# Twelve expert rows in flight instead of eight, and results read back, added and stored in eight pieces on two queues

## The chip, the cores and the metric

The kernel runs on one core of a Trainium2 chip. The metric is the device time of one execution in microseconds; of a kernel it is the median of its runs. A second number is the span of one profiled execution, from its first to its last recorded instruction.

## What is computed

An audio tower of one layer. Windows of 48 samples (stride 24) of 4 signals are projected to 128 features and put through a norm clamp (`_L0_tok_ref`), which gives 4 x 832 tokens. Attention with Fourier filters follows, and then a mixture of experts, where the change lies:

```python
    def _L0_ffn_ref(x, W_router, W1, b1, W2, b2):
        x_flat = x.reshape(B * T, C)
        probs = jax.nn.softmax(x_flat @ W_router, axis=-1)
        topk_p, topk_i = jax.lax.top_k(probs, TOP_K)
        topk_p = topk_p / topk_p.sum(axis=-1, keepdims=True)
        combine = (jax.nn.one_hot(topk_i, E, dtype=x_flat.dtype) * topk_p[..., None]).sum(axis=1)
        out = jnp.zeros_like(x_flat)
        for e in range(E):
            h = jax.nn.relu(x_flat @ W1[e] + b1[e])
            y = h @ W2[e] + b2[e]
            out = out + combine[:, e:e + 1] * y
        return out.reshape(B, T, C)
    h = _L0_tok_ref(...)
    h = h + _L0_attn_ref(_layernorm(h, axis=-1), ...)
    h = h + _L0_ffn_ref(_layernorm(h, axis=-1), ...)
```

## The kernel before

It is written engine by engine: each engine has one list of instructions, and semaphores order them. Four stages follow each other: tokens, queries and values; attention with routing, 28 tiles of 128 tokens; dispatch; the experts; and a tail that brings the results home.

**Dispatch.** Each token's normalised row (two f16 halves in the place of 128 floats), with its gate and its number, is scattered twice, once for each of its two experts, into a table `xbuf` in DRAM that is sorted by expert (POOL, indirect DMAs, L400).

**Experts.** The table is worked off in NS = 59 steps of 128 rows. A step n goes through the engines so:

- SP, `load_rows(n)`: reads the step's row number from a table (L278), waits until the slot is free (`yb_free[n % RING]`, L280) and loads 128 rows into `xin[:, n % RING]` (L284). RING is 8.
- PE, `turn(n)`: waits for the load, two transposes (L1144). DVE, `take_rows(n)` (L939), copies them to SBUF.
- PE, `up(n)`: works out in registers which expert's weights it needs, 12 matmuls (L975 to L977). ACT, `high(n)` (L557), and DVE, `low(n)` (L944), make two f16 halves of the result.
- PE, `down(n)`: 13 matmuls (L1178, L1183 to L1185). ACT, `weigh(n)` (L562), multiplies by the gate into `yb[:, n % RING]`.
- POOL, `give_back(n)` (L422): scatters the 128 rows of `yb` into `ybuf` in DRAM, by the numbers in `xin`. When it has landed, `yb_free[n % RING]` rises and the slot is free.

PE's order is `turn(n+3)`, `up(n+2)`, `down(n)` for each n, so `turn` runs three steps ahead of `down`.

**Tail.** `ybuf` holds two rows for each token. When all stores have landed, SP loads the four signals one after another into `yin[b]`, buffers of the attention that are free by now (`prob`, `probT`, `yTh`, `yTl`): 128 x 6 x 1 KB, the first 768 tokens, and then the 64 last tokens by a transfer of their own (L294, L296). DVE adds the two rows to `h`, for each signal four adds of 128x768 and 64x128 (L964), with a `drain` after each pair. SP stores `h` signal by signal, again as two transfers (L304, L306), after `out_ready`. Of the results' transfers all are in SP's queue; ACT's queue is not used there.

Of the kernel before, what the change touches and what calls it, by code (L numbers as in the profile page):

```python
# [17 lines left out]
ALU = mybir.AluOpType  # L18
# [3 lines left out]
P = 128  # L22
B, L = 4, 20000
SEG, STRIDE = 48, 24
N = (L - SEG) // STRIDE + 1
T = -(-N // P)
LAST = N - (T - 1) * P
# [12 lines left out]
DUMMY = E * R  # L40
ROW = P + 2
NS = (2 * B * N + E * (S - 1)) // S
RING = 8
HR = 3
ACT_TILES = 3
PACK = 8
# [11 lines left out]
def build(nc, x, wb, scale1, tables, filters, wr, wr0, w1, w10, w2, b2, out):  # L58
    ctx = ExitStack()
    with ctx:  # L60
        def sb(name, shape, dt=F32):
            return ctx.enter_context(nc.sbuf_tensor(name, shape, dt))

        def sem(name):
            return ctx.enter_context(nc.semaphore(name))
# [48 lines left out]
        h = sb("h", [P, NT, P])  # L114
        zmv = sb("zmv", [P, NT, 2])
        bst = sb("bst", [P, T, 6])
        f, frs, nmf = (sb(n, [P, NT]) for n in ("f", "frs", "nmf"))
# [19 lines left out]
        def halves(row):  # L137
# [30 lines left out]

        xin = sb("xin", [P, RING, ROW])
        xeT = sb("xeT", [P, HR, 2 * S], F16)  # L170
        yb = sb("yb", [P, RING, P])

# [5 lines left out]
        yin = [buf.rearrange("p (t k d) -> p t k d", t=T, k=2) for buf in (  # L178
            prob[:].rearrange("p a c -> p (a c)"), probT[:].rearrange("p a c -> p (a c)"),
            yTh[:].bitcast(F32), yTl[:].bitcast(F32))]  # L180

        xbuf = nc.dram_tensor("xbuf", [DUMMY + S, ROW], F32, kind="Internal").ap()
        ybuf = nc.dram_tensor("ybuf", [2 * B * N, P], F32, kind="Internal").ap()

# [26 lines left out]
        dup_ready = [sem(f"dup_ready{g}") for g in range(NGR)]  # L211

        xin_ready = [sem(f"xin_ready{r}") for r in range(RING)]
        (xe_mm, xe_ready, h_mm, huh_ready, hul_ready, e_mm, y_ready, out_ready) = map(sem, (
            "xe_mm", "xe_ready", "h_mm", "huh_ready", "hul_ready", "e_mm", "y_ready", "out_ready"))
        yin_ready = [sem(f"yin_ready{b}") for b in range(B)]

        yb_free = [sem(f"yb_free{r}") for r in range(RING)]

# [4 lines left out]
        def route_steps(t):  # L224

            first = [g for g, (_, z) in enumerate(GROUPS) if z + TAIL == t]
            second = [g for g, (_, z) in enumerate(GROUPS) if z + TAIL + 1 == t]
            return first, second
# [8 lines left out]
        def store_pad(eng, row0):  # L237

            eng.dma_start(xbuf[row0, :], pad_row[:]).then_inc(pads_stored, 16)

        block = ctx.enter_context(nc.Block())

        @block.sync
        def _(sp):

            for b in range(B):
                sp.dma_start(seg[:, b, 0:T - 1, 0:SEG],
                             bass.AP(tensor=x.tensor, offset=b * L,
                                     ap=[[STRIDE, P], [STRIDE * P, T - 1], [1, SEG]])).then_inc(ld_seg[b], 16)
                if b == 0:  # L250
                    sp.wait_ge(ones_seg, 1)
                sp.dma_start(seg[0:LAST, b, T - 1, 0:SEG],
                             bass.AP(tensor=x.tensor, offset=b * L + STRIDE * P * (T - 1),
                                     ap=[[STRIDE, LAST], [1, SEG]])).then_inc(ld_seg[b], 16)
            for dst, src in ((wr_sb, wr), (wr0_sb, wr0), (b2_sb, b2)):
                sp.dma_start(dst[:], src).then_inc(ld_small, 16)
            sp.dma_start(wall[:, 2 + E:2 + 2 * E, :], w2.rearrange("p (k c) -> p k c", c=WC)).then_inc(ld_w2, 16)
            sp.dma_start(wall[:, 2:2 + E, :], w1.rearrange("p (k c) -> p k c", c=WC)).then_inc(ld_w1, 16)
            sp.dma_start(rowB[:].rearrange("p t c -> p (t c)")[:, 0:(E - 1) * WC], w10[:, 0:(E - 1) * WC])\
                .then_inc(ld_w10, 16)  # L260
            sp.dma_start(w10_sb[E - 1], w10[:, (E - 1) * WC:E * WC]).then_inc(ld_w10, 16)

            sp.wait_ge(pad_const, 1)
            store_pad(sp, slice(DUMMY, DUMMY + S))

            sp.wait_ge(w1_ready, E)
            for g, (a, z) in enumerate(GROUPS):
                sp.wait_ge(x2l_ready, z)
                sp.dma_start(rowB[:, a:z, 0:P], rowA[:, a:z, 0:P]).then_inc(dup_ready[g], 16)
            sp.wait_ge(cnt_ready, 1)  # L270
            for e in range(E // 2):
                row = sp.value_load(tab_pad[0:1, e:e + 1], min_val=0, max_val=DUMMY - S)
                store_pad(sp, bass.ds(row, S))


            def load_rows(n):

                row = sp.value_load(tab_row[0:1, n:n + 1], min_val=0, max_val=DUMMY)  # L278
                if n >= RING:
                    sp.wait_ge(yb_free[n % RING], 16 * (n // RING))  # L280
                if n == 0:
                    sp.wait_ge(pads_stored, 16 * (E + 1))
                    sp.wait_ge(dispatched, 16 * 2 * NT)
                sp.dma_start(xin[:, n % RING, :], xbuf[bass.ds(row, S), :]).then_inc(xin_ready[n % RING], 16)  # L284

            sp.wait_ge(table_ready, 1)
            for n in range(NS):
                load_rows(n)


            def load_results(b):
                src = ybuf[2 * N * b:2 * N * (b + 1), :].rearrange("(n k) d -> n (k d)", k=2)
                dst = yin[b].rearrange("p i k d -> p i (k d)")
                sp.dma_start(dst[:, 0:T - 1, :], src[0:N - LAST, :].rearrange("(i p) d -> p i d", p=P))\  # L294
                    .then_inc(yin_ready[b], 16)
                sp.dma_start(dst[0:LAST, T - 1, :], src[N - LAST:N, :]).then_inc(yin_ready[b], 16)  # L296

            for r in range(RING):
                sp.wait_ge(yb_free[r], 16 * len(range(r, NS, RING)))
            for b in range(B):  # L300
                load_results(b)
            for b in range(B):
                sp.wait_ge(out_ready, b + 1)
                sp.dma_start(out[b, 0:N - LAST, :].rearrange("(i p) d -> p i d", p=P),  # L304
                             h[:, b * T:b * T + T - 1, :]).then_inc(st_out, 16)
                sp.dma_start(out[b, N - LAST:N, :], h[0:LAST, b * T + T - 1, :]).then_inc(st_out, 16)  # L306
            sp.wait_ge(st_out, 32 * B)

        @block.gpsimd
        def _(pool):  # L310
# [120 lines left out]
        def _(act):  # L431
# [81 lines left out]
            for t in range(NSTEP):  # L513
# [23 lines left out]
                k = t - W_SPLIT0  # L537
                if 0 <= k < NCH:
# [4 lines left out]
                    c = C_1 if k < E else C_2  # L543
# [5 lines left out]
            for e in range(E // 2, E):  # L549
                row = act.value_load(tab_pad[0:1, e:e + 1], min_val=0, max_val=DUMMY - S)  # L550
                store_pad(act, bass.ds(row, S))


            def high(n):

                act.wait_ge(h_mm, n + 1)
                nc.scalar.activation(huh[:, n % HR, :], ps[:, n % 4, :], ACT.Relu).then_inc(huh_ready, 1)  # L557

            def weigh(n):

                act.wait_ge(e_mm, n + 1)
                nc.scalar.activation(yb[:, n % RING, :], ps[:, 6 + n % 2, 0:P], ACT.Copy,  # L562
                                     scale=xin[:, n % RING, P:P + 1]).then_inc(y_ready, 1)
# [3 lines left out]
            for n in range(NS):  # L567
                if n + 2 < NS:
                    high(n + 2)
                weigh(n)  # L570

        @block.vector
        def _(dve):
            own = nc.vector
# [197 lines left out]
            for t in range(NSTEP):  # L772
# [15 lines left out]
                for g in second:  # L788
                    a, z = GROUPS[g]
                    n = z - a  # L790
# [6 lines left out]
                done = dve.drain()  # L797
# [91 lines left out]
                k = t - W_SPLIT0 - 1  # L889
                if 0 <= k < NCH:  # L890
                    c = C_1 if k < E else C_2
# [63 lines left out]
                if n + 2 < NS:  # L955
                    low(n + 2)

            for b in range(B):
                dve.wait_ge(yin_ready[b], 32)
                parts = ((slice(0, P), slice(0, T - 1)), (slice(0, LAST), slice(T - 1, T)))  # L960
                for k in range(2):
                    for p_, i_ in parts:
                        hb = h[p_, b * T + i_.start:b * T + i_.stop, :]
                        own.tensor_tensor(hb, hb, yin[b][p_, i_, k, :], ALU.add)  # L964
                    dve.drain()
                dve.drain().then_inc(out_ready, 1)

        @block.tensor
        def _(pe):
# [280 lines left out]
```

## Time and profile before

| | us |
|---|---|
| median of 3 runs | 354.02 (353.35 to 355.17) |
| the profiled execution | 350.89 |
| its span | 349.0 |
| PE busy in it | 244.5 (70%) |
| DVE busy | 222.2 (64%) |
| ACT busy | 165.2 (47%) |
| POOL busy | 164.4 (47%) |
| `xin<-xbuf` and `ybuf<-yb,xin` in the chain that ended last | 6% and 7% of the span |
| HBM read, written | 14.57 MB, 9.63 MB |

The shares of busy time are averages over stages with different limits, so each stage is to be read for itself. The expert steps go from about 219 to 329 us of the span, the tail from there to its end.

### The profile page before, as it was taken

The page shows a single profiled execution, that of the slowest core. Times are in us where ns is not written, and L with a number is a line of the kernel's source. Part 1 is how long each engine was busy: PE and PEld are TensorE (multiplying, and loading weights), DVE is VectorE, ACT ScalarE, POOL GpSimd, SP SyncE. Part 2 cuts the span into 40 slices and gives each one's busy share as a digit, 9 for nine tenths or more (in the row PEclk, how much of TensorE's full clock was granted, in tenths as well). Part 3 has the DMA queues.
Part 4 walks back from the last instruction along what each step waited for, and adds up shares of the span by engine and source line. Part 5 has one row for each costly group of instructions (what it writes and reads, how often), then busy time and mean ns, then how long its engine had stood idle before and what let it go on. Part 6 is the DMA issues. An engine that isn't in the chain of part 4 may idle for free.

```text
span 349.0 us, 8417 instructions
## 1 busy us (share of the span) xinstructions
PE 244.5 (70%) x2763; PEld 212.1 (61%) x2763; DVE 222.2 (64%) x840; ACT 165.2 (47%) x349; POOL 164.4 (47%) x205
## 2 busy tenths in 40 slices
PE   4931149599999399999986200699989899989300
PEld 3831126388887387877775100598879888979200
DVE  4677576579984689899998770254445555545155
ACT  3431128456666267777875200165556555546200
POOL 0130466941110088647768775055555565546500
PEclk9955567999999789999999555599999999999855
DMA  6970000000010002101112232222222223222099
GB/s 136 389 307 0 1 0 0 10 0 3 1 32 23 2 31 78 46 26 61 56 43 73 62 94 61 48 70 76 75 70 78 71 79 80 74 68 68 20 315 266
DMA packets 29121, 26.12 MB, mean 75 GB/s; under 512 B 7697, under 2 KB 26694, under 8 KB 28696
## 3 DMA queue, kind: packets, MB, share of 16 engines
q1 hardware_dynamic: 24336, 18.16, 17.4%
q0 software_dynamic: 3680, 6.88, 6.1%
q10 hardware_dynamic: 1064, 0.56, 0.6%
q8 instruction: 23, 0.38, 0.5%
q14 instruction: 18, 0.15, 0.1%
HBM read 14.57 MB, written 9.63 MB: 69 GB/s over the span
## 4 chain that ended last, share of the span: by engine, by line
PE 25%; issue 19%; DMA 17%; DVE 16%; POOL 14%; ACT 3%; SPq 2%; DVEq 2%; POOLq 0%
POOL xbuf L400 8%; DMA ybuf<-yb,xin 7%; DMA xin<-xbuf 6%; PE ps L1128 5%; PE ps L975 4%; PE ps L976 3%; PE ps L977 3%; POOL ybuf L422 3%; DVE nmax L752 2%; PE ps L1082 2%; DMA yTh<-ybuf 2%; POOL rstd L407 2%; DVE wall L893 1%; PE ps L1185 1%; PE ps L1183 1%
## 5 line engine op out<-in xcount | busy, mean ns | idle before, releaser
L422 POOL DMA_INDIRECT ybuf<-yb,xin x59 | 57.9, 981 | 54.9 <-ACT yb L562 34.1
L944 DVE SCALAR_TENSOR_TENSOR xTl<-ps,xTh 128x512 f16<-128x512 f32 x59 | 40.8, 691 | 47.2 <-ACT xTh L557 46.3
L557 ACT ACTIVATE xTh<-ps 128x512 f16<-128x512 f32 x59 | 35.2, 597 | 58.6 <-PE ps L977 57.3
L1128 PE MATMUL ps<-v,probT 128*128 128x128 f32 x392 | 52.3, 286 | 4.3 <-DVE h L820 3.9
L1128 PEld LDWEIGHTS ps<-v,probT 128*128 128x128 f32 x392 | 47.3, 196 | 6.9 <-DVE h L820 4.9
L975 PE MATMUL ps<-xeT,wall 128*128 128x128 f16 x236 | 44.3, 225 | 2.8 <-issue 0.7
L977 PE MATMUL ps<-xeT,wall 128*128 128x128 f16 x236 | 44.2, 224 | 0.0
L976 PE MATMUL ps<-xeT,wall 128*128 128x128 f16 x236 | 44.2, 224 | 0.0
L1183 PE MATMUL ps<-wall,xTh 128*128 x236 | 42.9, 220 | 0.0
L1184 PE MATMUL ps<-wall,xTl 128*128 x236 | 42.8, 220 | 0.0
L1185 PE MATMUL ps<-wall,xTh 128*128 x236 | 42.8, 220 | 0.0
L508 ACT ACTIVATE prob<-ps,nbias,inv_s 128x832 f32<-128x832 f32 x28 | 29.3, 1046 | 19.3 <-DVE h L820 15.5
L407 POOL TENSOR_TENSOR rstd<-veps,mhalf_c 128x1 f32<-128x1 f32 x28 | 16.7, 596 | 45.1 <-DVE veps L840 37.9
L526 ACT COPY probT<-ps 128x896 f32<-128x896 f32 x28 | 25.4, 906 | 23.4 <-PE ps L1082 22.9
L400 POOL DMA_INDIRECT xbuf<-rowA,slot x28 | 29.0, 1037 | 9.8 <-issue 7.6
L400 POOL DMA_INDIRECT xbuf<-rowB,slot x28 | 27.7, 989 | 7.9 <-issue 7.9
L1144 PE MATMUL ps<-identh,xin 128*128 128x128 f16 x118 | 16.9, 226 | 20.5 <-DMA xin<-xbuf 20.4
L752 DVE TENSOR_REDUCE nmax<-ps 128x1 f32<-128x832 f32 x28 | 28.5, 1017 | 3.5 <-PE ps L977 3.3
L1082 PE MATMUL ps<-tab,prob 128*128 128x128 f32 x196 | 26.8, 278 | 1.6 <-ACT prob L508 1.6
L975 PEld LDWEIGHTS ps<-xeT,wall 128*128 x236 | 23.5, 100 | 6.5 <-issue 6.2
L562 ACT ACTIVATE yb<-ps,xin 128x128 f32<-128x128 f32 x59 | 21.7, 367 | 8.5 <-PE ps L1185 1.3
L939 DVE COPY xeT<-ps 128x256 f16<-128x256 f16 x59 | 16.6, 282 | 14.0 <-PE ps L1144 13.8
(217 smaller groups left out, 640.7 us busy)
## 6 DMA issues: line engine op xcount, KB each, us to landing
wall<-in_w SPq DMA_DIRECT2D x2, 2048.0 KB, 10.1
xin<-xbuf SPq DMA_DIRECT2D x59, 65.0 KB
rowB<-in_w SPq DMA_DIRECT2D x1, 1792.0 KB, 16.2
out<-h SPq DMA_DIRECT2D x4, 384.0 KB, 3.9
ybuf<-yb,xin POOLq DMA_INDIRECT x59
rowB<-rowA SPq DMA_DIRECT2D x4, 192.0 KB, 2.5
prob<-ybuf SPq DMA_DIRECT2D x1, 768.0 KB, 4.9
probT<-ybuf SPq DMA_DIRECT2D x1, 768.0 KB, 6.4
```

Of the source, the lines that this page charges most:

```text
L400: pool.indirect_dma_start(xbuf, bass.IndirectOffsetOnAxis(ap=slot[0:v, k, t:t + 1], axis=0), rows[k][0:v, t, :], None, bounds_check=DUMMY ...
L422: pool.indirect_dma_start(ybuf, bass.IndirectOffsetOnAxis(ap=xin[:, n % RING, ROW - 1:ROW].bitcast(I32), axis=0), yb[:, n % RING, :], None ...
L557: nc.scalar.activation(huh[:, n % HR, :], ps[:, n % 4, :], ACT.Relu).then_inc(huh_ready, 1)
L752: own.tensor_reduce(nmax[:, u:u + 1], ps[:, 2 * u:2 * u + 2, 0:KH], mybir.AxisListType.XY, ALU.max)
L944: own.scalar_tensor_tensor(hul[:, n % HR, :], ps[:, n % 4, :], 0.0, huh[:, n % HR, :], ALU.max, ALU.subtract).then_inc(hul_ready, 1)
L975: mm(out_ap, lh, rh, start=True, stop=False)
L976: mm(out_ap, lh, rl, start=False, stop=False)
L977: return mm(out_ap, ll, rh, start=False, stop=True)
L1128: last = mm(ps[:, 6, 0:P], probT[:, u, i * P:(i + 1) * P], v32[:, b * T + i, :], start=(i == 0), stop=(i == T - 1))
L1183: mm(y, huh[:, n % HR, hid], whi, start=False, stop=False)
L1184: mm(y, hul[:, n % HR, hid], whi, start=False, stop=False)
L1185: last = mm(y, huh[:, n % HR, hid], wlo, start=False, stop=(c == HC - 1))
```

## The change

RING becomes 12, so that `xin`, `yb` and the semaphores `xin_ready` and `yb_free` have twelve slots. The tail is written anew in `results(eng, side)`, which SP calls with side 0 and ACT with side 1. The first 768 tokens of each signal are cut in two pieces of three tiles of 128 tokens, eight pieces in all, first the front halves of the four signals and then the back halves; the even ones are SP's, the odd ones ACT's. The 4 x 64 last tokens go together in one transfer, loaded by ACT into `xin` (which is free by then) and stored by SP. DVE adds the last tokens first (two adds of 64x512) and then piece after piece (two adds of 128x384 each, with one drain between them).

```diff
-RING = 8
+RING = 12
+        y_last = xin[:].rearrange("p r d -> p (r d)")[0:LAST, 0:B * 2 * P].rearrange("p (b c) -> p b c", b=B)
+        h_last = h[:].rearrange("p (b t) d -> p b t d", b=B)[0:LAST, :, T - 1, :]
+        PIECES = [(b, 3 * q) for q in range(2) for b in range(B)]
+        yin_ready = [sem(f"yin_ready{i}") for i in range(len(PIECES) + 1)]
+        sum_ready, last_ready = sem("sum_ready"), sem("last_ready")
+        def results(eng, side):
+            for r in range(RING):
+                eng.wait_ge(yb_free[r], 16 * len(range(r, NS, RING)))
+            y = ybuf.rearrange("(b n k) d -> b n (k d)", b=B, k=2)
+            mine = [i for i in range(len(PIECES)) if i % 2 == side]
+            if side:
+                eng.dma_start(y_last, y[:, N - LAST:N, :].rearrange("b p d -> p b d")).then_inc(yin_ready[-1], 16)
+            for i in mine:
+                b, t = PIECES[i]
+                eng.dma_start(yin[b].rearrange("p i k d -> p i (k d)")[:, t:t + 3, :],
+                              y[b, t * P:(t + 3) * P, :].rearrange("(i p) d -> p i d", p=P)).then_inc(yin_ready[i], 16)
+            if not side:
+                eng.wait_ge(last_ready, 1)
+                eng.dma_start(out[:, N - LAST:N, :].rearrange("b p d -> p b d"), h_last).then_inc(st_out, 16)
+            for i in mine:
+                b, t = PIECES[i]
+                eng.wait_ge(sum_ready, i + 1)
+                eng.dma_start(out[b, t * P:(t + 3) * P, :].rearrange("(i p) d -> p i d", p=P),
+                              h[:, b * T + t:b * T + t + 3, :]).then_inc(st_out, 16)
+            eng.wait_ge(st_out, 16 * (len(PIECES) + 1))
...
-            for b in range(B):
-                load_results(b)
...
+            results(sp, 0)
...
+            results(act, 1)
...
-            for b in range(B):
-                dve.wait_ge(yin_ready[b], 32)
-                parts = ((slice(0, P), slice(0, T - 1)), (slice(0, LAST), slice(T - 1, T)))
-                for k in range(2):
-                    for p_, i_ in parts:
-                        hb = h[p_, b * T + i_.start:b * T + i_.stop, :]
-                        own.tensor_tensor(hb, hb, yin[b][p_, i_, k, :], ALU.add)
-                    dve.drain()
-                dve.drain().then_inc(out_ready, 1)
+            dve.wait_ge(yin_ready[-1], 16)
+            for k in range(2):
+                own.tensor_tensor(h_last, h_last, y_last.rearrange("p b (k d) -> p b k d", k=2)[:, :, k, :], ALU.add)
+                done = dve.drain()
+            done.then_inc(last_ready, 1)
+            for i, (b, t) in enumerate(PIECES):
+                dve.wait_ge(yin_ready[i], 16)
+                hb = h[:, b * T + t:b * T + t + 3, :]
+                own.tensor_tensor(hb, hb, yin[b][:, t:t + 3, 0, :], ALU.add)
+                dve.drain()
+                own.tensor_tensor(hb, hb, yin[b][:, t:t + 3, 1, :], ALU.add).then_inc(sum_ready, 1)
```

## Rows read from the trace of the kernel before

**Rows 1.** The page's slices (40 equal ones, tenths busy), PE.

```profile
PE   4931149599999399999986200699989899989300
```

**Rows 2.** Windows: stretch, length; busy and count of PE, PEld, DVE, ACT, POOL; clock, DMA, GB/s.

```profile
236.00:327.00 91.00, 82.98 (x1384) 77.17 (x1381) 45.57 (x100) 49.77 (x104) 51.37 (x53) 1.00 0.27 72
...
331.10:332.50 1.40, 0.00 (x0) 0.00 (x0) 0.00 (x0) 0.00 (x0) 0.00 (x0) 0.50 0.50 106
332.50:342.00 9.50, 0.00 (x0) 0.00 (x0) 6.06 (x11) 0.00 (x0) 0.00 (x0) 0.50 1.09 341
342.00:345.80 3.80, 0.00 (x0) 0.00 (x0) 3.15 (x6) 0.00 (x0) 0.00 (x0) 0.50 1.14 338
346.40:348.00 1.60, 0.00 (x0) 0.00 (x0) 0.00 (x0) 0.00 (x0) 0.00 (x0) 0.50 1.01 264
```

**Rows 3.** Timeline of POOL, expert steps: start, duration, what, idle before it.

```profile
228.62 0.99 POOL L422 DMA_INDIRECT ybuf<-yb,xin  x1 [12.49 <-ACT yb L562]
...
246.86 0.98 POOL L422 DMA_INDIRECT ybuf<-yb,xin  x1 [0.53 <-issue]
248.37 0.98 POOL L422 DMA_INDIRECT ybuf<-yb,xin  x1 [0.53 <-issue]
250.70 0.98 POOL L422 DMA_INDIRECT ybuf<-yb,xin  x1 [1.35 <-ACT yb L562]
...
323.93 0.98 POOL L422 DMA_INDIRECT ybuf<-yb,xin  x1 [0.53 <-issue]
...
326.61 0.98 POOL L422 DMA_INDIRECT ybuf<-yb,xin  x1 [0.30 <-issue]
327.90 0.98 POOL L422 DMA_INDIRECT ybuf<-yb,xin  x1 [0.30 <-issue]
```

**Rows 4.** Waits in the window 225 to 349, or SP's from 215: total, times, longest.

```profile
PEld ps L975 <- issue: 6.0, 19, 0.4
PEld ps L1144 <- DMA xin<-xbuf: 5.9, 11, 0.8
...
SPq L284 <- DMA ybuf<-yb,xin: 33.6, 26, 3.1
```

**Rows 5.** The chain that ended last, one trip through a slot: start, duration, what.

```profile
302.16 0.38 ACT yb L562
...
303.30 3.53 DMA ybuf<-yb,xin
306.99 2.67 DMA xin<-xbuf
309.71 0.28 PE ps L1144 x2
```

**Rows 6.** Timeline of the weight loads, behind that trip.

```profile
310.13 0.10 PEld L975 LDWEIGHTS ps<-xeT,wall 128*128 x1 [0.32 <-issue]
```

**Rows 7.** Timeline of the tail, SP's queue and DVE.

```profile
330.12 0.39 SPq L294 DMA_DIRECT2D prob<-ybuf  x1
...
335.36 2.39 DVE L964 TENSOR_TENSOR h<-h,prob 128x768 f32<-128x768 f32 x4 [10.57 <-DMA prob<-ybuf]
...
343.01 2.38 DVE L964 TENSOR_TENSOR h<-h,yTl 128x768 f32<-128x768 f32 x4 [0.17 <-DMA yTl<-ybuf]
...
345.50 0.37 SPq L304 DMA_DIRECT2D out<-h  x1
```

**Rows 8.** DMA queues in the window 328 to 349: packets, MB, share.

```profile
q1 hardware_dynamic: 6912, 5.11, 81.4%
```

**Rows 9.** Groups of DVE instructions by form: busy, mean ns of one, idle before.

```profile
L964 DVE TENSOR_TENSOR h<-h,prob 128x768 f32<-128x768 f32 x2 | 1.9, 959 | 10.7 <-DMA prob<-ybuf 10.6
...
L908 DVE TENSOR_TENSOR past<-cum,stepno 128x512 f32<-128x512 f32 x1 | 0.7, 692 | 0.1
...
L964 DVE TENSOR_TENSOR h<-h,probT 64x128 f32<-64x128 f32 x2 | 0.6, 276 | 0.0
```

**Rows 10.** The chain in the last batch of adds.

```profile
343.97 0.19 DVEq L965
344.17 0.07 issue
```

More of the change, by code:

```diff
@@ L213, in build @@
         xin_ready = [sem(f"xin_ready{r}") for r in range(RING)]
-        (xe_mm, xe_ready, h_mm, huh_ready, hul_ready, e_mm, y_ready, out_ready) = map(sem, (
-            "xe_mm", "xe_ready", "h_mm", "huh_ready", "hul_ready", "e_mm", "y_ready", "out_ready"))
-        yin_ready = [sem(f"yin_ready{b}") for b in range(B)]
+        (xe_mm, xe_ready, h_mm, huh_ready, hul_ready, e_mm, y_ready) = map(sem, (
+            "xe_mm", "xe_ready", "h_mm", "huh_ready", "hul_ready", "e_mm", "y_ready"))
+        PIECES = [(b, 3 * q) for q in range(2) for b in range(B)]
+        yin_ready = [sem(f"yin_ready{i}") for i in range(len(PIECES) + 1)]
+        sum_ready, last_ready = sem("sum_ready"), sem("last_ready")
         yb_free = [sem(f"yb_free{r}") for r in range(RING)]
@@ L288, in _ @@
                 load_rows(n)
[L291 to L299, printed above, removed]
-            for b in range(B):
-                load_results(b)
-            for b in range(B):
[L303 to L307, printed above, removed]
+            results(sp, 0)
         @block.gpsimd
@@ L956, in _ @@
                     low(n + 2)
-            for b in range(B):
-                dve.wait_ge(yin_ready[b], 32)
-                parts = ((slice(0, P), slice(0, T - 1)), (slice(0, LAST), slice(T - 1, T)))
-                for k in range(2):
-                    for p_, i_ in parts:
-                        hb = h[p_, b * T + i_.start:b * T + i_.stop, :]
-                        own.tensor_tensor(hb, hb, yin[b][p_, i_, k, :], ALU.add)
-                    dve.drain()
-                dve.drain().then_inc(out_ready, 1)
+            dve.wait_ge(yin_ready[-1], 16)
[9 more added lines that the diff above has]
+                own.tensor_tensor(hb, hb, yin[b][:, t:t + 3, 1, :], ALU.add).then_inc(sum_ready, 1)
         @block.tensor
```

## Prediction

> **What bounds the kernel now.** I read the slices first: PE is busy in eight or nine tenths from slice 27 on, the expert stage, and not at all in the last two slices, where only DMA works [rows 1]. Then the windows. From 236 to 327 us TensorE has its full granted clock (1.00, that is 2.4 GHz) and DVE and ACT are busy half of the time; after 331 us nothing runs but DMA at about 340 GB/s and DVE's adds [rows 2]. So two stretches matter, the 59 expert steps and the tail.
>
> In the expert steps I take POOL's `give_back` as the clock of a step, because it follows each step once. Undisturbed steps come 1.51 us apart (246.86, 248.37); then one comes at 250.70, 2.33 us later [rows 3]. From step 0 at 228.62 to step 55 at 323.93 are 55 intervals in 95.31 us; at 1.505 us they would be 82.8. So 12.5 us are stalls. The last three intervals take 3.97 us together and the last 1.29 [rows 3]: POOL can go faster than 1.505 and isn't what sets it. PE is: a step is 27 matmuls (2 in `turn`, 12 in `up`, 13 in `down`), which makes 0.056 us each.
>
> Who makes the stalls: in the table of waits TensorE's weight loads waited 5.9 us for `xin<-xbuf` at L1144 (`turn`) and 6.0 us for "issue" at L975 (`up`), and SP's queue waited 33.6 us at L284 for `ybuf<-yb,xin`, 26 times [rows 4]. SP cannot load step n+8 before the results of step n have left the slot. One trip in the chain of waits: ACT's `weigh` at 302.16, POOL's store at 303.30, landed 3.53 us later, load landed, `turn` at 309.71 [rows 5]. That is 7.55 us, the longest that I found. `turn(n+8)` stands four steps behind `down(n)` on PE, so it is wanted after 4 x 1.505 = 6.0 us. The trip is too long by up to 1.5 us. The second half of the price comes behind it: right after that `turn`, at 310.13, PE has stood another 0.32 us at L975 [rows 6], because its sequencer sat in the wait and now works out the weight addresses with no matmul queued to hide them. This is the same loss under another name: in runs of undisturbed steps there is no such gap.
>
> **RING from 8 to 12.** It removes work from nobody and adds four slots. Now `turn(n+12)` is wanted eight steps behind `down(n)`, 12.0 us. The longest trip is 7.55 us, so 4.5 us are left over. Every wait of L284 for a store is then over before PE needs the data, and both kinds of PE idle time go. What is late next is PE itself at 1.505 us a step; POOL's 1.29 is below it [rows 3]. Gain 12.5 us. The ends: no step can be shorter than 1.505, so not more than 12.5; if only the waits that PE shows for the load went and the "issue" gaps belonged to the sequencer, about 6. I take the upper end, since undisturbed steps have no such gap: 1.51 us is what their 27 matmuls take [rows 3]. The four further loads at the start are issued while PE works on steps 0 to 3, and cost nothing: `turn(0)` to `turn(3)` wait for loads 0 to 3, which are issued as before. The final waits of SP on twelve semaphores instead of eight cost nothing either, since all but the last are long set.
>
> **The tail, before.** The first result load is issued at 330.12 [rows 7]. DMA moves 106 GB/s from 331.1 to 332.5 (0.15 MB) and 341 GB/s until 342.0: with the 3.41 MB of results that gives 332.5 + 3.26 / 0.341 = 342.05. Stores follow at 338 GB/s until 345.8, then a hole, then the last batch at 264 GB/s from 346.4 to 348.0 [rows 2]. The span ends at 349.0. The hole is the last adds: DVE starts the fourth batch at 343.01 and is done after 2.38 us, and the store issued at 345.50 flows 0.9 us later and has landed after 1.0 more [rows 7].
>
> **The tail, after.** The bytes are the same, 5.11 MB [rows 8], in packets of the same size. Two queues issue together; I let them share the engines equally, which this trace cannot show as it has one queue there. `y_last` (0.26 MB on ACT's queue) has landed when twice that has flowed: 332.5 + (0.52 - 0.15) / 0.341 = 333.6, and 0.8 us for landing (the first batch's 0.85 MB had flowed by 334.56 and DVE began at 335.36) gives 334.4. DVE's two adds of 64x512 cost at most what 128x512 does, 0.69 each, and 0.07 between them [rows 9, 10]: 335.9. An add of 128x384 lies between 64x128 at 276 ns and 128x768 at 959 ns [rows 9]: 0.55 us. A piece is two of them and 0.07, that is 1.17 us, and eight are 9.4: 345.3. Before, DVE had 10.2 us of work (four batches, 2.38 us and a gap of 0.17 each), so finer pieces don't shorten DVE's work, and it starts only 1 us sooner. Is a piece late? The last load has flowed at 342.05, plus 0.4 us for stores that slip in between on the other queue, plus 0.8: 343.3, while DVE wants it at 344.1. So DVE is the bound after 334.4, not the loads. The last store is issued at 345.4, flows at 346.3, is 0.20 MB at 264 GB/s or 0.75, and lands 1.0 later: 348.0. DMA alone gives the same: 342.05 + 1.70 / 0.338 = 347.1, and 1.0 for landing, 348.1. So 0.9 us are won in the tail.
>
> Its ends: were the slow 1.4 us at the start halved by two queues, DMA alone would end at 347.4, and the tail would win 1.6 if DVE kept up. Were a drain's 0.19 [rows 10] paid on top in each of the eight pieces, 1.5 in all, it would lose 0.6. I take the middle, 0.9, since the terms on which it rests are measured rows. ACT has nothing else to do in the tail, so its waits for sums hold up nobody; SP waits for `last_ready` before the sums, and that comes at 336, six microseconds before any store could flow behind the loads in its queue.
>
> The Trainium skill (DMA: Bandwidth & Descriptors, the measured bandwidth) says to batch DMAs to 1 MiB or more, and gives 341 GB/s for 1 MB and 138 for 64 KB. That speaks against cutting results in pieces of 384 KB. Here the trace disagrees for transfers queued behind each other: batches of 768 KB with one of 64 KB after each flow at 341 GB/s throughout [rows 2]. By the page's rule the tail would be longer; I carry it as a rival, priced from rows.
>
> **The sum.** 12.5 + 0.9 = 13.4. The profiled execution took 350.89 us with a span of 349.0: the span goes to 335.6, the execution to 337.5. The median of the runs is 354.02, 3.1 above the profiled one, and I subtract from it: 340.6. Own range 338.5 to 342.5.
>
> **The rivals.**
> - The "issue" gaps are PE's sequencer and stay. For: 6.0 us under that name, 19 times against 11 waits for the load. Against: rows of steps without one. Then the loop wins 6.5 and the tail 0.9: 346.6. Chance 0.14.
> - The tail gives nothing or loses, the loop wins all: 354.02 - 12.5 + 0.6 = 342.1. For: DVE is as loaded as before. Chance 0.13.
> - Small transfers don't fill the engines: all 5.11 MB at the 264 GB/s of the last batch, which ran alone [rows 2], take 19.4 us from 331.1, which ends 350.5, 1.0 landing, 351.5: 2.5 longer than before, 344.0. This is what the page's rule would do here. Chance 0.04.
> - The ring isn't what holds the steps: the load is late for another reason, for instance SP's own time for each load, and depth changes nothing. Against: L284 waits on the store 26 times. 353.1. Chance 0.02.
> - Slower: reads and writes from two queues on the same engines disturb each other, so that the tail's 5.11 MB move at the 106 GB/s of its first 1.4 us [rows 2] to the end. They then take 48.2 us instead of 16.9, 31.3 more, and the sum is 372.8. It decides below about 174 GB/s, where 5.11 MB take 29.4 us and eat the loop's 12.5. Against: one queue alone reaches 341. Chance 0.02.
>
> **How the numbers follow.** The forecast has 0.65. The range goes from 337 (tail at its best end, and 1.5 for the spread of 1.8 us among the runs of before) to 346.5, up to but hardly into the first rival. A measurement tells 0.5% (1.8 us) from no change. Faster: 0.65 + 0.14 + 0.13 + 0.04 = 0.96; same 0.02; slower 0.02.
>
> **What would show it.** PE's waits on `xin` at L1144 and its "issue" at L975 fall from 12 us to under 1; POOL's stores come 1.51 us apart from the first to the 56th; SP's wait at L284 stays large in sum, since SP now runs ahead and waits for slots, but nobody waits for SP. DVE is busy without a gap from about 4 us after the first result load to the last add, and the last store lands 18 us after that load's issue. The forecast is wrong if steps of over 1.6 us remain every four or five steps, or if DVE stands waiting for pieces.

## The result and the profile after

| us | before | after |
|---|---|---|
| median of the runs | 353.69 (350.07 to 355.17, 4 runs) | 340.63 (339.52 to 343.97, 4 runs) |
| the profiled execution | 350.89 | 343.97 |
| its span | 349.0 | 342.2 |

The ratio of the runs is 0.9659, with a 95% interval of 0.9574 to 0.9743. The change makes the kernel 13 us faster by the medians, and 12 us by the ratio. The predicted time, 340.6, is the measured one; that it is so to 0.03 us is luck, since the runs of one kernel lie up to 5 us apart. And the two profiled executions differ by only 6.9 us, where the prediction wanted 13.4. So I cut both spans at the same marks: POOL's first result store, its last one, and the first result load.

| part of the span, us | before | after | predicted gain | gain |
|---|---|---|---|---|
| start to first result store | 228.62 | 234.42 | 0 | -5.80 |
| first to last result store | 99.28 | 86.87 | 12.5 | 12.41 |
| last store to first result load | 2.22 | 2.23 | 0 | -0.01 |
| first result load to end | 18.88 | 18.68 | 0.9 | 0.20 |

The expert steps did what was forecast, the tail gave nearly nothing, and the front, in which no operation was changed, was 5.8 us longer in this execution. POOL in the changed kernel, its timeline (start, duration, what, idle before), which answers to [rows 3]:

```profile
234.42 0.99 POOL L433 DMA_INDIRECT ybuf<-yb,xin  x1 [12.92 <-ACT yb L573]
235.93 0.99 POOL L433 DMA_INDIRECT ybuf<-yb,xin  x1 [0.52 <-issue]
...
296.21 0.98 POOL L433 DMA_INDIRECT ybuf<-yb,xin  x1 [0.52 <-issue]
298.01 0.98 POOL L433 DMA_INDIRECT ybuf<-yb,xin  x1 [0.81 <-issue]
299.30 0.98 POOL L433 DMA_INDIRECT ybuf<-yb,xin  x1 [0.30 <-issue]
...
321.29 0.98 POOL L433 DMA_INDIRECT ybuf<-yb,xin  x1 [0.30 <-issue]
```

The stores come 1.50 or 1.51 us apart but for the first and the last ones and one at 298.01, which is POOL's own (its idle time is "issue") and is caught up in the next two. The waits answer to [rows 4]. In the window 235 to 321 of the changed kernel no wait of PE or of its weight loads is left in the table at all; SP alone still waits for stores to land, and nobody for SP:

```profile
ACT xTh L568 <- PE ps L992: 22.6, 55, 0.4
...
SPq L311 <- DMA ybuf<-yb,xin: 16.6, 16, 2.1
```

The window of the expert steps says it too (after the engines: granted clock, DMA share, GB/s). PE is busy in 84 of 86 us, in [rows 2] it was 83 of 91:

```profile
235.00:321.00 86.00, 84.12 (x1505) 83.82 (x1502) 49.06 (x110) 53.95 (x113) 56.47 (x58) 1.00 0.31 82
```

The tail in the timeline, which answers to [rows 7]:

```profile
323.52 0.38 SPq L256 DMA_DIRECT2D prob<-ybuf  x1
...
323.55 0.73 ACTq L253 DMA_DIRECT2D xin<-ybuf  x1
...
328.70 1.45 DVE L973 TENSOR_TENSOR h<-h,xin 64x512 f32<-64x512 f32 x2 [10.53 <-DMA xin<-ybuf]
330.26 0.56 DVE L979 TENSOR_TENSOR h<-h,prob 128x384 f32<-128x384 f32 x1
330.90 0.56 DVE L981 TENSOR_TENSOR h<-h,prob 128x384 f32<-128x384 f32 x1
...
339.08 0.56 DVE L981 TENSOR_TENSOR h<-h,yTl 128x384 f32<-128x384 f32 x1
```

DVE starts 5.18 us after the first load, where it took 5.24 before (330.12 to 335.36). It needs 10.9 us to its last add and is done 16.1 us after the first load; before it was 15.3. It stood once for a piece, 0.32 us at 331.79. Only the last, smaller store is quicker: 2.6 us from the last add to the end, against 3.6. DMA in stretches of the same tail, which answers to [rows 2]:

```profile
324.40:325.80 1.40, 0.00 (x0) 0.00 (x0) 0.00 (x0) 0.00 (x0) 0.00 (x0) 0.50 0.51 129
325.80:335.30 9.50, 0.00 (x0) 0.00 (x0) 5.77 (x11) 0.00 (x0) 0.00 (x0) 0.50 1.10 335
335.30:339.00 3.70, 0.00 (x0) 0.00 (x0) 3.48 (x7) 0.00 (x0) 0.00 (x0) 0.50 1.14 347
339.00:341.00 2.00, 0.00 (x0) 0.00 (x0) 0.57 (x2) 0.00 (x0) 0.00 (x0) 0.50 0.71 196
```

The slow start is as slow as before (129 GB/s against 106), the middle is as fast, and the hole at the end is smaller but there. And this is how the two queues (q1 is SP's, q10 ACT's) share the engines, in three stretches of the DMA view, 324.4 to 326.4, 326.4 to 327.4 and 327.4 to 328.6 (packets, MB, share):

```profile
q1 hardware_dynamic: 380, 0.38, 64.2%
q10 hardware_dynamic: 19, 0.02, 5.2%
...
q10 hardware_dynamic: 238, 0.23, 81.3%
q1 hardware_dynamic: 75, 0.07, 26.8%
...
q1 hardware_dynamic: 292, 0.29, 101.3%
q10 hardware_dynamic: 23, 0.02, 6.8%
```

First SP's piece 0 (384 packets), then ACT's last tokens (256), then SP's next piece: one transfer after the other, not side by side. Until 330.0 q10 has 313 packets and q1 177, and only behind that, 6.5 us after the first issue, are they even (352 and 357 until 332.0). DVE's list begins with the last tokens, which are the second to come.

### The profile page after: what moved, and what is told of

Read it like the earlier page. It is cut to its first block, busy times and chain, and to the rows that moved or that the text cites. A ratio compares the mean times of both kernels' runs of the same rounds, so it can differ in the third digit from the quotient of the medians.

```text
span 342.2 us, 8428 instructions
## 1 busy us (share of the span) xinstructions
PE 243.0 (71%) x2763; PEld 215.7 (63%) x2763; DVE 222.5 (65%) x842; ACT 165.4 (48%) x349; POOL 164.4 (48%) x205
## 4 chain that ended last, share of the span: by engine, by line
PE 43%; DVE 17%; issue 16%; POOL 13%; DMA 6%; ACT 3%; DVEq 2%; POOLq 0%; SPq 0%; ACTq 0%
POOL xbuf L411 8%; PE ps L990 6%; PE ps L992 6%; PE ps L991 6%; PE ps L1143 5%; PE ps L1198 4%; PE ps L1199 4%; PE ps L1200 4%; DVE nmax L765 3%; PE ps L1097 2%; DMA probT<-ybuf 2%; PE ps L1159 2%; POOL rstd L418 2%; PE ps L1008 2%; DVE wall L906 1%
## 5 line engine op out<-in xcount | busy, mean ns | idle before, releaser
L1097 PEld LDWEIGHTS ps<-tab,prob 128*128 128x128 f32 x196 | 23.1, 145 | 2.0 <-ACT prob L519 2.0
```

The costliest lines, as they stand in the source:

```text
L1097: last = nc.tensor.transpose(banks(4, NP)[:, i * P:(i + 1) * P], prob[:, u, i * P:(i + 1) * P], ident)
```

## The experiments

The theories. Of the steps: the ring holds them, and a stall comes when a slot's trip is longer than the steps that it has. Of the tail: DVE is the bound (the prediction), against DMA. Of the front: the clock that TensorE is granted.

All stage times in the table are from profiled executions (POOL's stores, the first result load, the span). "Full clock" is the moment in the first 20 us at which the trace's record of TensorE's granted clock begins, with the full level. Before it the views print 1.00 for want of a record; that the level was half there is read from the matmuls, which took twice as long (14 of them 3.19 us, and 2.00 at the full clock). In e3_ring10 there is no such record in the first 20 us, and its matmuls are slow until 51.4.

| kernel | ring | full clock at | first store at | first to last store | first load to end | median us |
|---|---|---|---|---|---|---|
| before | 8 | 8.4 | 228.62 | 99.28 | 18.88 | 353.69 |
| changed | 12 | 17.3 | 234.42 | 86.87 | 18.68 | 340.63 |
| e1_ring12 | 12 | 8.5 | 228.71 | 86.87 | 18.99 | 341.73 |
| e2_tail | 8 | 9.2 | 229.19 | 98.25 | 18.91 | 352.43 |
| e3_ring10 | 10 | none shown | 234.11 | 86.87 | 18.99 | 344.09 (1 run) |
| e4_ring7 | 7 | 14.5 | 231.27 | 125.60 | 18.90 | 379.86 (1 run) |
| e5_one_queue | 12 | 14.2 | 228.75 | 87.03 | 18.69 | 339.12 (1 run) |
| e6_order | 12 | 8.5 | 228.83 | 86.87 | 18.17 | 339.22 |
| e7_one_add | 12 | 8.5 | 228.90 | 86.87 | 18.50 | 338.27 (1 run) |
| e8_warm | 12 | 5.0 | 226.11 | 86.91 | 18.05 | 335.48 |
| e9_ring9 | 9 | 14.3 | 231.07 | 88.88 | 19.21 | 343.85 (1 run) |
| e10_warm_before | 8 | 4.6 | 225.40 | 98.76 | 19.13 | 347.41 |
| e11_warm2 | 12 | 6.8 | 227.62 | 86.86 | 18.49 | 336.76 |
| e12_warm3 | 12 | 7.0 | 224.58 | 86.87 | 18.02 | 336.51 |

The medians are of different rounds, in which the kernel before had between 351.33 and 353.69, so that they compare only to about 2 us. The stage times have a spread too. First to last store is 98.25 to 99.28 in the three executions with eight slots, and 86.86 to 87.03 in all with ten or more. The old tail took 18.88 to 19.21 in its six executions, the changed one 18.68 and 18.91, and that of e6_order 18.02 to 18.49 in four. A difference of 0.3 us between two tails of one execution each shows nothing.

**The ring alone.**

```diff
-RING = 8
+RING = 12
```

> The kernel before with RING = 12 alone, its old tail kept. Theory (the ring holds the steps): the 59 stores of POOL come 1.51 us apart, 86.8 us from first to last in place of 99.3, and PE's waits for the load and its issue gaps in the expert stage both fall from about 6 us to under 1. The median falls by 12.5 us, to about 341. Rival (the issue gaps belong to PE's sequencer): they stay at 6 us, the stores take about 93 us, and the median is about 347.

Measured: a ratio to the kernel before of 0.9735 (0.9615 to 0.9856), median 341.73; the runs tell a gain, of 1.4 to 3.9%, and the steps tell where it lies. The steps take 86.87 us, to the hundredth what they take in the changed kernel:

```profile
228.71 0.99 POOL L422 DMA_INDIRECT ybuf<-yb,xin  x1 [12.60 <-ACT yb L562]
...
315.58 0.98 POOL L422 DMA_INDIRECT ybuf<-yb,xin  x1 [0.30 <-issue]
```

Both kinds of PE idle time are gone, so the "issue" gaps were not the sequencer's own. The rival falls.

**The tail alone.** The changed kernel with `RING = 8`.

> The changed kernel with RING = 8, so the new tail alone. The prediction's step gives it 0.9 us against the kernel before. The trace of the changed kernel says 0.2: from the first result load to the end of the span 18.7 us against 18.9 before. Theory now: 18.7 again, with stalled steps in front of it as before (about 99 us from first to last store), and a median within 1 us of the kernel before. Rival: the tail wins 0.9 or more once the steps are as they were, 18.0 us or less.

Measured: 18.91 us from the first load to the end, against 18.88 with the old tail. The median, 352.43, is 1.3 us below that of the kernel before, which the spread of the runs (348.44 to 354.63) doesn't tell from nothing; the steps took 98.25. The theory had 18.7 and the rival 18.0, so neither number was hit; the new tail as it stands wins nothing that I could measure.

**Ten, nine and seven slots.** The kernel before with another number.

> The kernel before with RING = 10. A step's trip from its weighing to the next turn in its slot was at most 7.55 us; a ring of 10 gives it six steps, 9.0 us. Theory: no stall is left, 86.8 us from first to last store, as with twelve. Rival (depth itself helps, by more traffic in flight or by fewer waits of any kind): some stalls are left, over 88 us.

> The kernel before with RING = 9. A slot's trip has five steps, 7.5 us, and the longest trip found with eight slots was 7.55. Theory (a stall for each trip that is longer than the steps it has): almost none is left, 87 to 88 us from first to last store. Rival (just-in-time loads still cost the issue gaps of 0.3 us, since the sequencer needs its lead): several such gaps stay, 89 us or more.

> The kernel before with RING = 7. A slot's round is four steps on PE (6.0 us) and the trip of about 7 us, 13.0 us in all, divided by seven slots: 1.86 us a step. Theory: about 55 x 1.86 + 4 = 106 us from first to last store, 7 more than before, and nearly every trip ends in a stall. Rival (the stalls come from single late loads, not from the mean of the round): the loss is small, under 3 us.

With ten, 86.87 again: the step from ten to twelve buys nothing here. With nine, 88.88, between the 88 of the theory and the 89 of the rival, and the rival was right about the small gaps. The waits of e9_ring9 from 232 to 320:

```profile
PEld ps L975 <- issue: 1.0, 4, 0.3
PEld ps L1144 <- DMA xin<-xbuf: 0.9, 2, 0.6
```

Four gaps but only two waits for the load: two of the gaps (0.32 us each) stand behind those waits, and two (0.17 and 0.24) behind a `turn` that was not seen to wait. A load that comes just in time seems to cost about 0.2 us still. That the sequencer stood in the wait for it is my reading; no run shows the sequencer itself. By it the lead must be longer than the trip by that much.

With seven my number was far off, 125.6 instead of 106. The waits of e4_ring7 from 232 to 357, and three windows of it:

```profile
PEld ps L1144 <- DMA xin<-xbuf: 26.1, 24, 2.5
...
PEld ps L975 <- issue: 7.6, 25, 0.4
```

```profile
229.50:256.80 27.30, 21.19 (x348) 19.27 (x346) 11.93 (x26) 12.19 (x26) 12.76 (x13) 1.00 0.22 60
256.80:260.20 3.40, 3.40 (x36) 3.40 (x34) 0.98 (x2) 1.18 (x3) 0.56 (x1) 0.50 0.21 55
...
284.10:287.50 3.40, 3.40 (x36) 3.40 (x34) 0.98 (x2) 0.99 (x3) 0.38 (x1) 0.50 0.23 59
```

My formula was wrong. I had put the round of a slot at four steps of 1.505 us and the trip. But the four steps between `turn(n)` and the end of `down(n)` run at the stalled pace too. With s the pace, RING x s = 4 x s + trip, so s = trip / (RING - 4). From 121.63 us for 55 steps with seven slots s is 2.21 and the trip 6.6; from 95.31 with eight, s is 1.73 and the trip 6.9. The two agree, and they fit the trips themselves: from `weigh(n)` to the `turn` in its slot, those on which PE waited took 7.08 us on average with eight slots (11 of them, 6.45 to 7.54) and 6.42 with seven (24, 5.36 to 7.49). For nine slots it gives under 1.505, which is why only single long trips stall there. In these 2.21 is also some loss of clock: in three stretches of 3.4 us PE was granted half of it (two stand above), about 5 us in all, which eight slots did not show.

**One queue in the tail.** All in SP's queue, in the order last tokens, piece 0 to 7:

```diff
-            mine = [i for i in range(len(PIECES)) if i % 2 == side]
-            if side:
+            mine = list(range(len(PIECES)))
+            if True:
...
-            if not side:
+            if True:
...
-            results(act, 1)
```

> The changed kernel with all loads and stores of the tail in SP's queue, in the order last tokens, piece 0 to 7, and nothing on ACT's. In the changed kernel SP's piece 0 flowed first, ACT's last tokens after it, and only from 5 us on both queues side by side. Theory (the second queue brings nothing, since the engines work the first transfers off one after another): the last tokens land first, DVE starts at about 3.7 us from the first load in place of 5.2, and the end comes 18.0 us after the first load or sooner, against 18.7. Rival (two queues keep the engines better filled): the tail is longer than 19.0 us.

DVE and the end of the span (336.7) in e5_one_queue, whose first load was issued at 318.01:

```profile
321.85 1.45 DVE L972 TENSOR_TENSOR h<-h,xin 64x512 f32<-64x512 f32 x2 [9.18 <-DMA xin<-ybuf]
...
332.22 0.56 DVE L980 TENSOR_TENSOR h<-h,yTl 128x384 f32<-128x384 f32 x1
```

DVE starts after 3.8 us, as said, and its last add ends at 14.8, 1.35 sooner than in the changed kernel. But the end comes after 18.69, the same as with two queues. Neither theory had this: in this one execution neither one queue nor DVE's earlier end changed the end. From the last add to the end it is now 3.9 us. There is no hole in the transfers any more, as there is in the changed kernel before its last store, but they thin out for 1.5 us. In windows, first the changed kernel's hole, then the end of e5_one_queue:

```profile
340.15:340.55 0.40, 0.00 (x0) 0.00 (x0) 0.00 (x0) 0.00 (x0) 0.00 (x0) 0.50 0.13 36
...
332.80:334.50 1.70, 0.00 (x0) 0.00 (x0) 0.00 (x0) 0.00 (x0) 0.00 (x0) 0.50 1.15 344
334.50:336.00 1.50, 0.00 (x0) 0.00 (x0) 0.00 (x0) 0.00 (x0) 0.00 (x0) 0.50 0.43 127
```

So in the changed kernel the last store still waits for DVE, and with one queue the transfers themselves are the bound. Why they thin out there is open.

**Half of DVE's work.** Only the second row of each piece is added:

```diff
-                own.tensor_tensor(hb, hb, yin[b][:, t:t + 3, 0, :], ALU.add)
-                dve.drain()
```

> The changed kernel with one add for each piece in place of two, and no drain between: the first expert's row is not added for the first 768 tokens of each signal. DVE's work in the tail falls from 10.4 to about 6 us, the transfers stay. Theory (DVE is the bound): the tail ends where DMA alone would, 17.8 us after the first load, against 18.7. Rival (DMA is the bound): 18.5 or more.

Measured: 18.50 against 18.68. DVE waits for data at four of the eight pieces now, before it did at one. Timeline of e7_one_add, the fourth piece and the last one:

```profile
328.78 0.56 DVE L979 TENSOR_TENSOR h<-h,yTl 128x384 f32<-128x384 f32 x1 [1.23 <-DMA yTl<-ybuf]
...
331.68 0.56 DVE L979 TENSOR_TENSOR h<-h,yTl 128x384 f32<-128x384 f32 x1 [0.42 <-DMA yTl<-ybuf]
```

Its last add ends at 332.24, 4.3 us before the span does. So DMA is the bound of this tail. How far DVE was behind it in the changed kernel this run doesn't tell: the 0.2 us are less than the spread, and in this execution the last tokens came later (DVE began after 5.74 us), so some tenths may hide in that. The end is far from the 17.8 that was expected, and e6_order below, with all of DVE's work, ends sooner.

**The adds in the order of landing.** Piece 0 first, then the last tokens, then 2, 1, 4, 3, 6, 5, 7; the last tokens' store moves behind piece 0's:

```diff
+        ORDER = (0, 2, 1, 4, 3, 6, 5, 7)
...
-                eng.wait_ge(sum_ready, i + 1)
+                if i == 2:
+                    eng.wait_ge(last_ready, 1)
+                    eng.dma_start(out[:, N - LAST:N, :].rearrange("b p d -> p b d"), h_last).then_inc(st_out, 16)
+                eng.wait_ge(sum_ready, ORDER.index(i) + 1)
...
-            dve.wait_ge(yin_ready[-1], 16)
...
-            for i, (b, t) in enumerate(PIECES):
+            for j, i in enumerate(ORDER):
+                if j == 1:
+                    add_last()
```

> The changed kernel with DVE's adds in the order in which the loads landed in its trace: piece 0, last tokens, 2, 1, 4, 3, 6, 5, 7; the same loads on the same queues. Theory (DVE is the bound of the new tail and loses 1.4 us at its start, waiting for the last tokens while piece 0 is there): the adds start about 3.8 us from the first load, end at 15.2 in place of 16.1, and the span's end comes at 17.9 in place of 18.7. Rival (the DMA engines are the bound, DVE has slack): the end stays at 18.6 or more. The median of the runs goes down by under 1 us, less than its spread.

Timeline of e6_order, whose first load was issued at 317.93 (span 336.1):

```profile
321.70 0.56 DVE L985 TENSOR_TENSOR h<-h,prob 128x384 f32<-128x384 f32 x1 [9.11 <-DMA prob<-ybuf]
...
323.33 1.45 DVE L975 TENSOR_TENSOR h<-h,xin 64x512 f32<-64x512 f32 x2 [0.44 <-DMA xin<-ybuf]
...
332.52 0.56 DVE L987 TENSOR_TENSOR h<-h,yTl 128x384 f32<-128x384 f32 x1
```

The adds start at 3.77 and end at 15.15, as expected, and the end comes at 18.17: 0.5 us won, where the DVE theory wanted 0.8 and the DMA theory nothing. The three later executions with this order have 18.05, 18.49 and 18.02, so that its mean is 18.18, against 18.80 for the order of the change (two) and 19.02 for the old tail (six). It fits a tail in which DVE's order costs about 0.6 us, and in which DMA is the bound close behind it: the transfers of e6_order flow at 340 GB/s until 334.6, 1.5 us before the span's end, without the hole. The ratio to the kernel before is 0.9686 (0.9604 to 0.9769), not to be told from that of the changed kernel.

**TensorE busy from the start.** The front, which has the same code in all, differs between executions before the first store: 228.6 to 234.4. TensorE's first real work in the kernel before, in the changed kernel and in e8_warm:

```profile
4.86 3.19 PE L984 MATMUL ps<-tab,seg 128*49 128x128 f32 x14 [4.86 <-DMA seg<-in_x]
7.98 2.03 PE L993 MATMUL ps<-wb_sb,segT 49*128 49x128 f32 x14
```

```profile
5.48 3.19 PE L999 MATMUL ps<-tab,seg 128*49 128x128 f32 x14 [5.48 <-DMA seg<-in_x]
8.60 3.35 PE L1008 MATMUL ps<-wb_sb,segT 49*128 49x128 f32 x14
```

The first 14 matmuls take the same 3.19 us, the next 14 take 2.03 or 3.35: in the one execution the clock has risen, in the other not before 17.3. (The expectation below speaks of five kernels; they were six, and e3_ring10, one of the two with the latest store, had no early full clock at all.) So I gave TensorE something to do in the time in which it waits for the samples, on top of e6_order:

```diff
+            own.memset(warm[:], 0.0)
+            dve.drain().then_inc(warm_ready, 1)
...
+            pe.wait_ge(warm_ready, 1)
+            for _ in range(9):
+                mm(ps[:, 7, :], warm[:, 0:P], warm[:], start=True, stop=True)
```

> e6_order with nine matmuls of 512 columns on a tile of zeros on TensorE before its first real work, while it waits for the first samples (until 4.9 or 5.5 us in the traces). In the traces of five kernels the first result store of the expert steps came at 228.6, 228.7, 229.2, 231.3, 234.1 or 234.4 us, with the same code before it; the late ones are those in which TensorE got its full clock at 14 to 17 us and not at 8.4. Theory (that is chance of when the clock rises, and it comes from how late PE gets busy): with PE busy from 1 us on, the full clock comes by 8.4 us or sooner, the first store at 228.6 or before, and the spread of the runs shrinks from about 5 us to under 2; the median falls to about 338. Rival (the spread has another cause): first store and spread stay as they are, up to 5 us apart.

```profile
1.21 3.96 PE L1053 MATMUL ps<-warm 128*128 128x512 bf16 x9 [1.21 <-DVEq L592]
5.00 2.00 PE L1009 MATMUL ps<-tab,seg 128*49 128x128 f32 x14
7.01 1.80 PE L1018 MATMUL ps<-wb_sb,segT 49*128 49x128 f32 x14
```

The first real matmuls take 2.00 us in place of 3.19. The first store comes at 226.11, the median is 335.48, the ratio 0.9541 (0.9491 to 0.9591), and six runs lie between 333.98 and 336.43. That beats both kernels. The spread is 2.5 us; I had written under 2. The first store was to come at 228.6 or before, and it did; but not by the early clock alone, as the last dispatch shows (the scatter behind which the first rows can be loaded), in e6_order and in e8_warm, start and time to landing:

```profile
215.34 3.42 DMA xbuf<-rowB,slot
...
214.69 2.16 DMA xbuf<-rowB,slot
```

Of 2.72 us between the first stores of the two only 0.65 were won up to this dispatch. Another 1.24 lie between it and the first load (3.61 and 2.37 us), and 0.83 in the first steps, where the clock rose sooner. The stretch from last dispatch to first load is 3.4 to 4.2 us in all ten executions without the nine matmuls and 2.35 to 2.37 in all four with them. Why the landing is quicker no run tells.

> The kernel before, ring of eight and old tail, with the nine matmuls on zeros at TensorE's start and nothing else. Theory (the early clock is what makes runs of one kernel differ): the first store at 226.1 as in e8_warm, the median 3 us or more below the kernel before in the same rounds, and its runs lie within 2.5 us. Rival (what e8_warm gained came with the ring or the tail): no gain, or the same spread of 6 us.

On the kernel before, the same nine matmuls give 0.9907 (0.9866 to 0.9948): ten runs between 345.66 and 348.78, while 17 runs of the kernel before lay between 348.43 and 355.82 beside them. So the gain is 0.5 to 1.3% and comes with the matmuls and not with the ring or the tail. The spread falls from 7.4 to 3.1 us, where I had said 2.5. The first store is at 225.40, 3.22 sooner than in the kernel before: 1.62 up to the last dispatch, 1.12 from there to the first load, 0.48 in the first steps.

**TensorE busy before the expert steps.** It stands idle there for 15 us, and its clock is half in the first steps. A second group of 38 and of 54 such matmuls after the router's last transpose:

```diff
+            for _ in range(38):
+                mm(ps[:, 7, :], warm[:, 0:P], warm[:], start=True, stop=True)
             pe.wait_ge(table_ready, 1)
```

> e8_warm with 38 more such matmuls after the router's last transpose, where TensorE stands idle for 15 us until the first expert rows land (203.9 to 219.0 in e8_warm). There the granted clock was half from 192.7 to 223.4. Theory (being idle let the clock fall, and being busy brings it back before the steps begin): the first steps run at full clock, and 57 matmuls that took about 0.107 us each take 0.056, so the first store comes 2.5 to 3 us sooner, at about 223.4, and the median is 332.5 to 333. Rival (the clock follows a schedule of its own): first store at 226, median as e8_warm, 335.5.

> e11_warm2 with 54 matmuls in the second group in place of 38. There they brought the full clock at 208.2, but were done at 215.0; TensorE then stood idle for 5.1 us, and the clock had fallen again at 218.5, before the first expert rows came at 220.2. 16 more at about 0.21 us bridge 3.4 us of it, to 218.5. Theory (the clock follows what TensorE does): the full clock lasts into the expert steps, the first store comes 2.5 to 3 us sooner than without, at about 223.5, and the median is 332.5 to 333 against 335.5 of e8_warm. Rival (the clock falls at this place whatever TensorE does): half clock at the first steps again, median 335.5 or more.

No gain: medians of 336.76 and 336.51, against 335.48 without, and ratios to the kernel before of 0.9595 (0.954 to 0.9651) and 0.9568 (0.9526 to 0.9609), against 0.9541. The full clock came with the dummy work and was gone again when the steps began. Windows of e12_warm3, where the last dummy matmul ended at 215.4 and the first rows came at 217.35:

```profile
191.30:204.90 13.60, 4.31 (x31) 2.41 (x32) 9.78 (x65) 2.33 (x10) 10.66 (x12) 0.50 0.22 66
204.90:218.60 13.70, 11.01 (x52) 4.83 (x51) 3.08 (x13) 0.00 (x0) 6.94 (x8) 1.00 0.28 78
218.60:222.00 3.40, 3.33 (x33) 3.26 (x33) 1.28 (x3) 0.89 (x2) 0.00 (x0) 0.50 0.26 61
222.00:300.00 78.00, 78.00 (x1399) 78.00 (x1398) 46.20 (x104) 49.89 (x104) 49.10 (x51) 1.00 0.33 88
```

TensorE had stood for 1.9 us and then worked with gaps, and the clock fell 1.3 us after the rows had come. Neither theory is shown: the clock did follow the work upwards (at 208.2 in e11_warm2 and at 204.9 here, in the middle of the idle time of the others), but I did not manage to carry it over the seam. That the first store came at 224.58 in e12_warm3 isn't the steps' doing: its last dispatch, at 213.06, and the first store are 11.5 us apart, in e8_warm 11.4 (214.69 and 226.11).

## Why the prediction was right, and where not

- **What bounds the steps, and the 12.5 us.** Right: 12.41, and 12.4 with the ring alone. The stalled steps themselves vary by 1 us between executions (98.25 to 99.28), so the last digit is luck. Slots, PE at 1.505 us as the next limit, and the two kinds of idle time as one loss all held. e1_ring12 shows it: both kinds end together. The reason that the prediction gives for the second kind, the sequencer's address work, fits e9_ring9 but stays a reading.
- **The slack of twelve slots.** Right, and more than enough: ten did the same. The prediction compared the trip with the steps that it has at the unstalled pace, which is the right test for whether stalls end; it is not a formula for how large they are, as e4_ring7 showed.
- **The tail's 0.9 us.** Mis-sized: it was 0.2 in the changed kernel and nothing in e2_tail, where a comparison can tell them apart at all. The step that failed is "the last tokens have landed at 333.6 plus 0.8", that is 4.3 us after the first load, from the assumption that two queues share the engines equally from the first packet. They came after 5.18, and that 0.9 is as large as the difference between the 17.9 us forecast for the tail and the 18.68 measured. The terms behind it were right: 1.45 us for the last tokens (1.5 in the sum), 9.4 for the eight pieces, of which 0.32 was one late piece, and 2.6 for the last store. "DVE is the bound" held for the changed kernel, in which the transfers stop before the last store; with the adds in the order of landing the tail takes 18.18 on average, 0.8 less than the old one, which is nearly the forecast 0.9. But the bound behind it is close. With half of DVE's work gone, or with DVE 1.35 us earlier in one queue, the tail still took 18.50 and 18.69. The prediction's other term, "DMA alone gives the same", 18.0 us after the first load, was too short by 0.2 to 0.7 in these runs. By the prediction's own sign, DVE was not to stand for a piece, and it did once.
- **The front at 0.** Right as a statement of the change, but the profiled execution was 5.8 us longer there, and the span came out at 342.2 where the sum had 335.6. The prediction took the spread of the runs as noise around the whole and did not look where it was made. The median is of four executions and hides this in part, and that it came out so exactly is luck; e1_ring12, whose full clock came at 8.5 as in the kernel before, has a span of 336.8. (The 5.8 us are 5.4 up to the last dispatch and 0.4 behind it.)
- **Small transfers.** The rival that pieces of 384 KB don't fill the engines fell: the middle of the tail moved 335 and 347 GB/s, before 341 and 338. The Trainium skill (DMA: Bandwidth & Descriptors, on issuing engines) says that DMAs from several engines run on the same 16 engines, and that issuing from several saves only the time of the issue. Here the traces agree, one execution each: 18.69 us with one queue (e5_one_queue), 18.68 with two.
- **The range.** Its low end is given as 337, but its own terms (0.7 for the tail's best end, 1.5 for the spread) give 338.4. The measured median lies above both.
- **The chances.** That the change does little in the tail had 0.13 as a rival; by the stages it is that rival's tail with the forecast's steps, and the two differ by less than the runs can tell.

## What to carry to other kernels

In a ring of RING slots whose consumer is k steps behind its producer, write down the trip of one slot (result out, landed, next load in) and compare it with (RING - k) steps: if it is longer, the pace is trip / (RING - k), and each slot too few costs more than the last. Stop at the first depth whose lead exceeds the longest trip by a few tenths. Here nine slots (7.5 us of lead) left single stalls and ten (9.0) left none. When one engine works off transfers of two queues, take from the trace the order in which they land, and work in that order. Before a tail is cut finer, add up its bytes over the rate of its own rows: where that is within a microsecond of the present end, only the start and the last store are to be won. And cut the spans of two executions at marks that both have, before the difference of two medians is put down to an edit.

## What the runs showed of the hardware that I had not expected

- The moment of TensorE's full clock in the first 20 us differs between executions of the same code, and the late ones go with a first store up to 5.8 us later: full at 8.4 to 9.2 us in five of the kernels, at 14 to 17 in four, and not in the first 20 us in one. When TensorE worked on zeros from 1.2 us on it was full at 4.6 to 7.0 in all four. The start of its work alone doesn't decide it: 5.24 us went with 8.5 in e6_order, and 5.11 with 14.2 in e5_one_queue, where moreover the first store was not late. What does is open. The Trainium skill (TensorE: Matmul & The Clock Gate, on what happens at the clock gate) says that the moment differs from run to run of one kernel, by 0.5 us either way. That it differs agrees; by how much does not, 8.4 against 17.3 us here.
- Two queues that issue within 0.03 us of each other are not served side by side at first: the first three transfers went one after the other, from 5 us after the first issue both flowed (177 and 313 packets in 1.4 us), and only from 6.5 us evenly.
- The first 1.4 us of result loads run at 106 GB/s with one queue and 129 with two, against 335 to 341 after it. I have no run that tells why.
- The last scatter of the dispatch was followed by the first load after 3.4 to 4.2 us in ten executions and after 2.35 to 2.37 in the four in which TensorE had begun on zeros at 1.2 us, 213 us earlier. That is open too.
